# A transformer tower on one core: the tail's ternary product of tile 1 in another place, its moments on other engines

### Which function is being tuned?

```python
out = x2 + gelu(layernorm(x2) @ W1 + b1) @ W2 + b2       # "down" is the product with W2
h = layernorm(h + out)                                   # "tail rows"
xh = h @ H                                               # Hadamard rotation, 256 x 256
scale = clip(max(abs(xh), axis=-1), 1e-5) / 7
xq = clip(round(xh / scale), -8, 7) * scale              # 4-bit activations
wq = ternary(weight)                                     # -1, 0, 1 times a scale per row
h = layernorm(h + xq @ wq.T)                             # the result
```

### What was edited?

TensorE's ternary product of tile 1 goes from the middle of tile 2's down product to behind tile 3's down product; tile 2's transposes come after two parts of tile 3's down product instead of three; tile 3's transposes come before the transposes of tile 2's quantised rows. VectorE still adds tile 1's ternary product to its rows, but behind tile 3's residual sum, and no longer takes tile 1's moments. In their place ScalarE makes two passes over these rows with an accumulator output, one for the sum and one for the squares about the mean, and GpSimd computes the mean, the variance, the inverse root and the shift. Tile 1's last norm on ScalarE stands behind the scaling of tile 3's rows and ahead of the copy of tile 3's transposed quantised rows. On VectorE tile 3's low half comes before its statistics, and its quantisation before the aggregate.

```diff
@@ -187,6 +187,7 @@
         var = sb("var", [P, NT])
         rstd = sb("rstd", [P, NT])
         var_tail = sb("var_tail", [P, NT])
+        row_sum = sb("row_sum", [P, 3])
         eps_scaled = sb("eps_scaled", [P, NT])
         shift_tail = sb("shift_tail", [P, NT])
         v_sd = sb("v_sd", [P, B, HD])
@@ -255,6 +256,8 @@
         tern_ready, tern_T, ternT_hi_s, ternT_split = sem("tern_ready"), sem("tern_T"), sem("ternT_hi_s"), sem("ternT_split")
         fin_done, var4, rstd4, out_ready, last_out_ready = (
             sem("fin_done"), sem("var4"), sem("rstd4"), sem("out_ready"), sem("last_out_ready"))
+        rows_summed, row_summed, mean_ready, row_squared = (
+            sem("rows_summed"), sem("row_summed"), sem("mean_ready"), sem("row_squared"))
         dve_done = sem("dve_done")
         warm_ready = sem("warm_ready")
         pool_done = sem("pool_done")
@@ -759,16 +762,15 @@
             ternary(0)
             down(2, range(0, 2))
             quant_transposes(1)
-            down(2, range(2, 4))
-            ternary(1)
-            down(2, range(4, FJ))
-            down(3, range(0, 3))
+            down(2, range(2, FJ))
+            down(3, range(0, 2))
             tail_transposes(2)
-            down(3, range(3, 5))
+            down(3, range(2, 5))
             rotate(2)
             down(3, range(5, FJ))
+            ternary(1)
+            tail_transposes(3)
             quant_transposes(2)
-            tail_transposes(3)
             add_rows(2)
             rotate(3)
             ternary(2)
@@ -943,6 +945,17 @@
                 act.wait_ge(quantum_inverse, t - 1)
                 act.wait_ge(tail_rows_ready, t + 1)
                 nc.scalar.activation(f_rows[:, t], tail_rows[:, t], ACT.Copy, scale=qinv[:, t:t + 1]).then_inc(rows_scaled, 1)
+
+            def result_sums(t):
+
+                act.wait_ge(rows_summed, 1)
+                nc.scalar.activation(o_rows[:, t], f_rows[:, t], ACT.Copy, accum_out=row_sum[:, 0:1]).then_inc(row_summed, 1)
+
+            def result_squares(t):
+
+                act.wait_ge(mean_ready, 1)
+                nc.scalar.activation(o_rows[:, t], f_rows[:, t], ACT.Square, bias=row_sum[:, 1:2],
+                                     accum_out=row_sum[:, 2:3]).then_inc(row_squared, 1)
 
             def quant_copy(t):
                 act.wait_ge(quant_T, t + 1)
@@ -967,11 +980,13 @@
             quant_copy(1)
             last_norm(0)
             tail_hi(2)
-            last_norm(1)
             scale_tail_rows(2)
             tail_hi(3)
             quant_copy(2)
+            result_sums(1)
+            result_squares(1)
             scale_tail_rows(3)
+            last_norm(1)
             quant_copy(3)
             last_norm(2)
 
@@ -1273,8 +1288,8 @@
                 dve.wait_ge(fin_done, t + 1)
                 dve.wait_ge(tail_rows_ready, t + 1)
                 after(n_quantum)
-                return step(nc.vector.scalar_tensor_tensor(f_rows[:, t], down_bank[t][:, 0:D], qstep[:, t:t + 1],
-                                                           tail_rows[:, t], ALU.mult, ALU.add))
+                return nc.vector.scalar_tensor_tensor(f_rows[:, t], down_bank[t][:, 0:D], qstep[:, t:t + 1],
+                                                      tail_rows[:, t], ALU.mult, ALU.add)
 
             def last_stats(t, n_sum):
                 after(n_sum)
@@ -1337,18 +1352,18 @@
             split_gelu(1, 4)
             n_quant1 = quantise(1, row_size(1))
             split_gelu(1, 6)
-            last_moments(0, last_sum(0, n_quant0))
-            last_moments(1, last_sum(1, n_quant1))
+            last_moments(0, step(last_sum(0, n_quant0)))
             tail_sum(2)
             n_stats2 = tail_stats(2)
             tail_lo(2)
             tail_variance(2, aggregate(2, n_stats2))
             quantise(2, row_size(2))
             tail_sum(3)
+            last_sum(1, n_quant1).then_inc(rows_summed, 1)
+            tail_lo(3)
             n_stats3 = tail_stats(3)
-            tail_lo(3)
+            quantise(3, row_size(3))
             tail_variance(3, aggregate(3, n_stats3))
-            quantise(3, row_size(3))
             scaled_eps(2)
             scaled_moments(2)
             scaled_eps(3)
@@ -1380,7 +1395,7 @@
 
             def tail_scale(t, ready):
 
-                pool.wait_ge(ready, t + 1)
+                pool.wait_ge(ready, max(t, 1))
                 after(step(nc.gpsimd.tensor_tensor(rstd[:, t:t + 1], var[:, t:t + 1], neg_half[:, 0:1], ALU.pow)))
 
             def tail_shift(t, done):
@@ -1394,7 +1409,7 @@
                     tail_scale(t, var4)
                     tail_shift(t, rstd4)
                 else:
-                    inverse_root(t, 1, var4, t + 1, rstd4)
+                    inverse_root(t, 1, var4, t, rstd4)
 
             def ternary_part(dst, a, threshold, compare):
 
@@ -1475,7 +1490,14 @@
             split_gelu(1, 5)
             split_gelu(1, 7)
             result_norm(0)
-            result_norm(1)
+            pool.wait_ge(row_summed, 1)
+            nc.gpsimd.tensor_scalar(row_sum[:, 1:2], row_sum[:, 0:1], -1.0 / D, None, ALU.mult).then_inc(mean_ready, 1)
+            pool.wait_ge(var3, 2)
+            after(step(nc.gpsimd.tensor_scalar(var[:, 1:2], var_tail[:, 1:2], EPS, None, ALU.mult)))
+            pool.wait_ge(row_squared, 1)
+            after(step(nc.gpsimd.tensor_scalar(var[:, 1:2], row_sum[:, 2:3], 1.0 / D, var[:, 1:2], ALU.mult, ALU.add)))
+            after(step(nc.gpsimd.tensor_tensor(rstd[:, 1:2], var[:, 1:2], neg_half[:, 0:1], ALU.pow)))
+            nc.gpsimd.tensor_scalar(shift_tail[:, 1:2], row_sum[:, 1:2], rstd[:, 1:2], None, ALU.mult).then_inc(rstd4, 1)
             result_norm(2)
             result_norm(3)
 
```

### What did one profiled run look like?

One profiled execution on the slowest core, in us unless ns is written; L12 is line 12 of the kernel. 1 busy time (PEld: TensorE's weight loads), 2 busy tenths in 40 slices (PEclk: granted clock), 3 DMA queues, 4 the chain that ended last, 5 costly groups with the idle time before them and its releaser, 6 DMA issues.

```text
span 97.6 us, 2980 instructions
## 1 busy us (share of the span) xinstructions
PE 84.3 (86%) x1209; PEld 72.2 (74%) x1209; DVE 65.6 (67%) x173; ACT 47.8 (49%) x115; POOL 47.0 (48%) x65
## 2 busy tenths in 40 slices
PE   4997999979999986997999999999999999886400
PEld 2376899878788565966979789989999999844200
DVE  4848985769569255795654889699548677577610
ACT  0096750041355831497769655992736932342300
POOL 7702329611603999409993497989203344000410
PEclk9999999999999999999999999999999999999995
DMA  1999977999940272100000000000000000210011
GB/s 31 388 322 337 291 164 164 270 365 368 302 149 3 59 156 64 43 24 0 7 0 7 0 3 0 7 0 0 0 0 0 7 0 5 58 48 0 0 51 56
DMA packets 9581, 9.15 MB, mean 94 GB/s; under 512 B 3552, under 2 KB 8544, under 8 KB 9568
## 3 DMA queue, kind: packets, MB, share of 16 engines
q1 hardware_dynamic: 8032, 7.52, 27.0%
q10 hardware_dynamic: 1536, 1.44, 5.0%
HBM read 7.65 MB, written 0.52 MB: 84 GB/s over the span
## 4 chain that ended last, share of the span: by engine, by line
PE 51%; DVE 15%; ACT 11%; ACTq 4%; issue 4%; POOL 4%; SPq 3%; DMA 3%; POOLq 1%; DVEq 0%
PE bank L358 30%; PE bank L350 8%; PE bank L448 3%; PE bank L460 3%; SPq L299 3%; DMA blocks<-k_rows 3%; ACTq L793 2%; PE bank L556 2%; POOL rstd L1379 2%; DVE early L1189 2%; ACT early_r L801 2%; DVE stats L1035 2%; ACTq L791 1%; DVE early_r L993 1%; ACT L295 1%
## 5 line engine op out<-in xcount | busy, mean ns | idle before, releaser
L358 PE MATMUL bank<-early_r 128*128 128x256 f32 x88 | 12.3, 287 | 0.6 <-DVE early_r L993 0.5
L358 PEld LDWEIGHTS bank<-early_r 128*128 128x128 f32 x88 | 11.0, 190 | 1.2 <-DVE early_r L993 0.8
L358 PE MATMUL bank<-late_r,w_hi 128*128 128x256 f32 x64 | 11.6, 286 | 0.0
L927 ACT ACTIVATE ff_space<-bank,b1c 128x256 f32<-128x256 f32 x16 | 8.0, 502 | 6.6 <-PE bank L358 6.6
L824 ACT ACTIVATE early<-turned_rows 128x64 f32<-128x64 f32 x16 | 4.1, 255 | 12.4 <-DVE turned_rows L1031 12.2
L358 PEld LDWEIGHTS bank<-late_r,w_hi 128*128 128x128 f32 x64 | 9.3, 189 | 0.1
L350 PE MATMUL bank<-cst,early 128*128 128x128 f32 x44 | 8.0, 296 | 1.5 <-DVE early L1263 1.3
L1379 POOL TENSOR_TENSOR rstd<-var,neg_half 128x2 f32<-128x2 f32 (+1 forms) x6 | 4.3, 710 | 8.5 <-DVE var L1045 5.2
L358 PE MATMUL bank<-w_hi,early_r 128*128 128x256 f32 x40 | 8.3, 286 | 0.0
L350 PEld LDWEIGHTS bank<-cst,early 128*128 128x128 f32 x44 | 5.3, 148 | 4.0 <-DVE early L1263 1.7
L1031 DVE STREAM_TRANSPOSE turned_rows<-bank 128x64 f32<-128x64 f32 x16 | 3.9, 245 | 6.2 <-PE bank L460 6.2
(11 more groups left out here) (154 smaller groups left out, 222.3 us busy)
## 6 DMA issues: line engine op xcount, KB each, us to landing
ff_space<-in_L_attn_W_dram SPq DMA_DIRECT2D x2, 1024.0 KB, 8.9
early<-in_x_dram SPq DMA_DIRECT2D x3, 512.0 KB, 7.2
early<-in_L_tok_W_dram ACTq DMA_DIRECT2D x3, 256.0 KB, 3.3
x<-in_L_tok_pos_emb_dram ACTq DMA_DIRECT2D x4, 128.0 KB, 8.7
blocks<-k_rows SPq DMA_DIRECT2D x4, 128.0 KB, 2.7
out_dram<-early SPq DMA_DIRECT2D x4, 128.0 KB
cst<-in_consts_dram SPq DMA_DIRECT2D x1, 456.0 KB, 4.8
a_in<-in_L_attn_A_dram SPq DMA_DIRECT2D x1, 256.0 KB, 9.8
```

The source lines that it names most:

```text
L358: ins = nc.tensor.matmul(dst, lhs[i][a], rhs[i][b], start=first and n == 0, stop=last and n == len(passes) - 1, skip_group_check=check)
L927: ins = nc.scalar.activation(dst, bank[j % 4][:, (j // 4) * D:(j // 4 + 1) * D], ACT.Gelu, bias=b1c[:, j:j + 1])
```

### How long did it take before?

| | before |
|---|---|
| time, median of 3 runs (lowest to highest) | 99.21 us (98.37 to 99.42) |
| profiled execution: its time / its span | 99.36 us / 97.6 us |
| PE busy | 84.3 us (86%) |
| DVE busy | 65.6 us (67%) |
| ACT busy | 47.8 us (49%) |
| POOL busy | 47.0 us (48%) |

### Did it help?

The edit saved 0.61% of the run time.

| | before | changed |
|---|---|---|
| median of all runs of the first comparison (20 each) | 99.66 us | 99.19 us |
| ratio to before, 95% interval | | 0.9939 (0.991 to 0.9968) |
| profiled execution: its time / its span | 99.36 / 97.6 us | 97.84 / 96.0 us |
| VectorE busy | 65.6 us | 63.8 us |
| ScalarE busy | 47.8 us | 48.9 us |

The kernel is 0.6% faster; the medians differ by 0.47 us. A second comparison on another occasion gave 99.69 and 99.22 us, again 0.47 us, and a ratio of 0.9917 (0.988 to 0.9954). The ratios leave out the runs in which the chip was in a slower state, that is, over 1.5% above the fastest; the medians are over all runs, and their ratio is 0.995 in both comparisons.

What follows compares the result with a forecast made beforehand. The prediction took the last 20 us to be bound by one chain of engines waiting for each other: 0.85 us saved on TensorE, given back in ScalarE's wait for tile 1's norm, hence 99.3 us, range 98.5 to 100.1.

Steps and rivals of the forecast that it cites:

- no change: Whole kernel: predicted 99.3 us, with a chance of 0.75 of staying within 1% of the time before.
- The transposes of tile 2 come 0.85 us sooner: TensorE before tile 2's transposes: the ternary product (4 matmuls) and one down part (3) leave, 7 x 0.121 = 0.85 us.
- The 0.85 us are given back on ScalarE: ScalarE, last tiles: tile 1's norm starts near 89.6, takes 0.60 and releases tile 3's copy near 90.2, where it stood.
- The prices: Added work: sums about 0.51 us, GpSimd's stretch before the norm about 1.4, norm 0.60, accumulator read-out perhaps 0.1 to 0.3.
- the rival of 100.3 us: ScalarE: accumulating passes take twice 0.51 us, or Square loads another table; copy slips another 1.0 us; slower by over 1%: 0.17.
- the ScalarE wait: Tile 3's copy on ScalarE stands behind tile 1's norm, which waits for GpSimd; this gives back the 0.85 us.

### Why was the prediction wrong?

The forecast was 99.3 us beside 99.21 known then, no change; the kernel took 99.19 us beside 99.66 and came out 0.6% faster (ratio 0.9939, 0.991 to 0.9968). The time lies in the forecast's range, but by a sum that had no gain in it: what failed is "no change". Times "behind the mark" are counted from the start of the transposes of tile 1's quantised rows on TensorE, a point that both kernels have.

The main cause: the end of this kernel is set by the queue of its stores, and the change let tile 2's store go out 0.45 us sooner, so that its packets ended 0.40 us sooner, while tile 3's went out when it did before. Tile 3's store then waited 0.18 and 0.32 us (two traces) behind tile 2's packets instead of 0.66; that is the time from its issue to its first packet, less the 1.17 us that this takes on a free queue. From the mark to the end the kernel took 18.58 us in both traces instead of 18.96. When in the changed kernel tile 2's store alone was held back to about its old distance from tile 3's (0.97 us; 1.08 before), the kernel took 99.88 us beside 99.86 for the kernel before (ratio 1.0013, 0.9973 to 1.0052) and tile 3's first packet came 0.5 us later: the gain was gone. When tile 2's store was left out of the kernel before, its end came 0.53 us sooner with VectorE's last operation where it was. Tile 1's store, late now, is not needed for the gain: without it the trace of the changed kernel ends at the same 18.58 us (its median was 0.29 us lower, within the noise).

Point by point:

- The transposes of tile 2 come 0.85 us sooner, since two pieces of TensorE's work leave the stretch ahead of them: right, 0.85 us. The tail of tiles 2 and 3 moves with them by 0.78 to 0.85 us up to tile 3's quantisation, which starts 9.78 us behind the mark instead of 10.56.
- The 0.85 us are given back on ScalarE, where tile 3's copy waits for tile 1's norm and stands at 90.2, where it was: right. It starts 11.57 us behind the mark in both kernels; that it fits to the hundredth is luck, since two errors of about 0.1 us cancel (the norm came 0.07 us later than in the sum, the copy 0.50 us behind it instead of 0.60). The prices held: accumulator read-outs of 0.20 and 0.19 us (0.1 to 0.3 named), 1.5 us from the read-out to the shift on GpSimd (1.4 named), 0.6 us for the norm. No function table was loaded for the squares, whose pass took 0.51 us, so the rival of 100.3 us did not arise.
- From tile 3's copy standing where it was, the prediction went on to a kernel that takes the time of before: this step failed. It took the end of the last tile's arithmetic for the end of the kernel. Behind VectorE's last operation the kernel before still took 4.2 us for its last store, from issue to completion (93.35 to 97.56), and 0.66 us of these were a wait in the queue. The term that is missing from the sum is what tile 2 does with its gain. Its moments don't pass through ScalarE's blocked stretch: VectorE takes them right behind tile 3's quantisation, now at 10.66 us behind the mark instead of 11.14 (the rest of the 0.78 us goes to tile 3's aggregate and variance, which the change puts in between), GpSimd's root follows, and its norm on ScalarE ends 0.45 us sooner. The gain that tile 3 gives back, tile 2 keeps, and the store queue turns it into time.
- Removing the ScalarE wait, which the prediction's account makes the place to work on, brings nothing here: with tile 1's norm put behind tile 3's copy VectorE's last operation came 0.86 us sooner, but the kernel took 99.68 us beside 99.86 (ratio 0.9985, 0.9959 to 1.0012), since the three stores then stood back to back and tile 3's waited 1.22 us. With tile 2's store left out of that kernel as well it took 98.41 us.

The Trainium skill, in "DMA: Bandwidth & Descriptors", section "Queues, rings and completion order", says that on each DMA engine descriptors are consumed in ring order; the traces agree, the last store's first packet coming within 0.05 us of the end of the one ahead (16.58 and 16.63 us behind the mark in the kernel before). "DMA: Bandwidth & Descriptors" of the Trainium skill, section "Anatomy of one DMA — SWDGE (gpsimd) path", fits a transfer that GpSimd issues as about 2.0 us plus its bytes at 436 GB/s, by which the bytes of one of these stores, which SyncE issues, would take 0.3 us, an estimate. Measured were 1.6 to 2.05 us of packets, at 64 to 84 GB/s, and the measurement decides.

What stays open: the traces' 0.38 us is 0.4% of the time; the medians differ by 0.47 us in both comparisons, but the second one's ratio (0.9917, 0.988 to 0.9954) asks for 0.5% at least, which 0.38 us is just short of. Every kernel but the changed one has a single trace. The mark itself lies between 77.46 and 79.48 us in the eight traces, too wide a scatter to tell whether part of the gain is there. Why one store's packets take 1.6 us in one trace and 2.05 in another was not tried.

### What carries over to other kernels?

The chain of waits that a profile shows may end with the last arithmetic; look at what runs from there to the end of the span, and put the stores' own time beside the distance between their issues. Where stores of 1.65 us are issued 1.1 us apart, as here, the one before the last is on the critical path, and a change that finishes the last but one tile sooner shortens the kernel even when the last tile gains nothing. Conversely, a shorter chain for the last tile gains nothing while the stores ahead of it still run.

### What did the runs show of the hardware?

- A store of 128 KB in rows of 1 KB kept the DMA engines busy for only 20 to 27% of its time and still held up the next one on its queue: 64 to 84 GB/s, whether the store stood alone (1.74 us, 73 GB/s) or in a row. From issue to first packet tile 2's and tile 3's stores took 1.17 us on a free queue (1.21 to 1.29 us those whose issuing instruction took 0.58 to 0.70 us instead of 0.53), and from the end of the last packet to the end of the span it took 0.72 to 0.74 us.
- An activation with an accumulator output is two instructions on ScalarE; the read-out took 0.19 to 0.20 us behind passes of 0.42 and 0.51 us.
- In the first trace of the changed kernel TensorE's granted clock was 0.84 on average over the stretch with tile 3's last product, after the engine had stood idle for 0.80 us, and at 0.50, that is 1.2 GHz, behind it; in the second trace, after the same wait, it was 1.00 there. From that product's start to VectorE's moments it took 0.87 us in the first and 0.77 in the second, and that difference is the 0.10 us by which VectorE's last operation came later. The stores hid it: both traces ended 18.58 us behind the start of tile 1's quantised transposes.
